# A chained 384-piece DRAM-to-DRAM transfer ahead of every embedding eviction of ScalarE

**Profiler page.** One profiled execution on the slowest core, in us unless ns is written; L12 is line 12 of the kernel. 1 busy time (PEld: TensorE's weight loads), 2 busy tenths in 40 slices (PEclk: granted clock), 3 DMA queues, 4 the chain that ended last, 5 costly groups with the idle time before them and its releaser, 6 DMA issues.

```text
span 443.6 us, 9586 instructions
## 1 busy us (share of the span) xinstructions
PE 368.3 (83%) x3895; PEld 307.2 (69%) x3895; DVE 223.2 (50%) x524; ACT 158.6 (36%) x257; POOL 250.1 (56%) x247
## 2 busy tenths in 40 slices
PE   0852977887987998799997997899987996888698
PEld 0632745676875977598875876798766875786695
DVE  2733688762776555431866546421856646210210
ACT  2230444553233345234334255124243344124243
POOL 6777577777777637773767247773767257100000
PEclk9985999999998999899998999899998999898899
DMA  7996232935464235242454144242553142032000
GB/s 196 232 267 192 79 88 77 241 98 141 107 143 105 80 81 136 73 119 56 126 126 110 41 110 111 74 117 59 127 129 107 34 122 57 20 83 34 3 3 0
DMA packets 45126, 45.52 MB, mean 103 GB/s; under 512 B 29983, under 2 KB 31527, under 8 KB 45083
## 3 DMA queue, kind: packets, MB, share of 16 engines
q1 hardware_dynamic: 35780, 27.38, 24.7%
q0 software_dynamic: 7680, 15.74, 14.0%
q10 hardware_dynamic: 1623, 1.79, 1.6%
HBM read 40.03 MB, written 4.85 MB: 101 GB/s over the span
## 4 chain that ended last, share of the span: by engine, by line
PE 61%; DMA 10%; DVE 10%; ACT 9%; SPq 6%; issue 4%; ACTq 0%; DVEq 0%
PE ps_build L721 29%; PE ps_dense L768 9%; PE ps_gram L745 8%; DMA id_raw<-ids_onehot_dram 7%; PE ps_dense L797 6%; ACT embT L555 5%; SPq L317 4%; DVE hot L445 3%; DVE table L422 2%; PE ps_gram L730 2%; ACT table L544 2%; DMA gram_dram<-gram 2%; PE ps_dense L805 1%; DVE pairT L422 1%; DMA raw<-tbl_dram 1%
## 5 line engine op out<-in xcount | busy, mean ns | idle before, releaser
L406 POOL DMA_INDIRECT rows<-tbl_dram,idx x240 | 249.3, 1039 | 127.7 <-issue 66.7
L721 PE MATMUL ps_build<-hot,table 125*128 125x512 f32 x768 | 202.8, 420 | 55.4 <-DVE hot L445 55.1
L721 PEld LDWEIGHTS ps_build<-hot,table 125*128 125x128 f32 x768 | 151.2, 203 | 96.2 <-issue 25.0
L445 DVE TENSOR_SCALAR hot<-id_raw 125x512 fp32r<-125x512 f32 x384 | 155.4, 445 | 52.1 <-PE ps_build L721 48.2
L555 ACT COPY embT<-ps_build 128x512 f32<-128x512 f32 x48 | 57.9, 1206 | 175.2 <-PE ps_build L721 168.5
L745 PE MATMUL ps_gram<-embT 128*53 128x52 f32 x1792 | 47.0, 213 | 8.0 <-ACT embT L555 5.0
L745 PEld LDWEIGHTS ps_gram<-embT 128*53 128x53 f32 x1792 | 45.2, 129 | 11.7 <-ACT embT L555 6.7
L453 DVE COPY gram<-ps_gram 117x416 f32<-117x416 f32 x28 | 16.2, 590 | 64.4 <-PE ps_gram L745 36.4
L768 PE MATMUL ps_dense<-pairT,w1p 120*128 120x256 f32 (+1 forms) x252 | 34.8, 283 | 0.0
L436 DVE TENSOR_SCALAR id_raw<-id_raw,vocab 125x512 f32<-125x512 int32 x48 | 23.8, 497 | 18.7 <-DMA id_raw<-ids_onehot_dram 18.7
L768 PEld LDWEIGHTS ps_dense<-pairT,w1p 120*128 120x128 f32 (+1 forms) x252 | 32.3, 192 | 0.0
(11 more groups left out here) (61 smaller groups left out, 126.9 us busy)
## 6 DMA issues: line engine op xcount, KB each, us to landing
id_raw<-ids_onehot_dram SPq DMA_DIRECT2D x48, 256.0 KB
raw<-tbl_dram SPq DMA_DIRECT2D x12, 448.0 KB
gram_dram<-gram SPq DMA_DIRECT2D x56, 84.5 KB
rows<-tbl_dram,idx POOLq DMA_INDIRECT x240
bot<-bottom_dram SPq DMA_DIRECT2D x7, 128.0 KB
w1p_raw<-w_pairs_dram ACTq DMA_DIRECT2D x1, 720.0 KB
raw<-tbl_dram SPq DMA_DIRECT2D x12, 52.0 KB
w2s<-w_dram ACTq DMA_DIRECT2D x1, 512.0 KB
```

The source lines that it names most:

```text
L406: nc.gpsimd.indirect_dma_start(rows[:, t % 2, s * D:(s + 1) * D], None, tables[f], bass.IndirectOffsetOnAxis(idx[:, TILES * i + t, f:f + 1 ...
L445: nc.vector.tensor_scalar(hot[0:VP, a % HOT_SLOTS, :], shifted, float(v), None, ALU.is_equal).then_inc(hot_made, 1)
L721: last = nc.tensor.matmul(bank[:, :], table[0:VP, n, bits, v * D:(v + 1) * D], hot[0:VP, a % HOT_SLOTS, :], start=(v == bits == 0), stop=( ...
```

**Timings so far.**

| What | Value |
|---|---|
| time, median of 3 runs | 445.03 us (444.73 to 446.14) |
| the profiled execution: its time, its span | 445.63 us, 443.6 us |
| granted TensorE clock, mean | 0.95 |
| busy: PE, DVE, ACT, POOL | 83%, 50%, 36%, 56% |
| DMA packets, data | 45126, 45.52 MB |
| DMA queue of ScalarE (q10) | 1623 packets, 1.6% of 16 engines |
| chain that ended last | PE 61%, DMA 10%, DVE 10%, ACT 9%, SPq 6% |
| ACT idle ahead of the hot evictions (L555), until PE | 168.5 us in 46 waits |

**Computes.**

```
e = jnp.stack([tbl_0[ids[:, 0]], ..., tbl_26[ids[:, 26]]], axis=1)      # (2048, 27, 128)
interactions = jnp.einsum('bfd,bgd->bfg', e, e)
x = interactions.reshape(B, F * F)[:, TRIL_IDX]                          # 351 pairs
h = jnp.concatenate([bottom, x, bottom], axis=1)
h = jnp.maximum(h @ W_top1 + b_top1, 0.0)                                # (607, 512)
h = jnp.maximum(h @ W_top2 + b_top2, 0.0)                                # (512, 256)
y = h @ W_top3                                                           # (256, 1)
```

**Change tried.** From block 1 on, ahead of each of the 28 hot and rows evictions of a block, ScalarE waits until all spare transfers ordered so far have landed, then orders one more, and then goes on to wait for its bank and evict it. One transfer takes 16 of the 27 ids (64 bytes) of each of the first 384 samples to a DRAM buffer that nothing reads. There are 84 of them, all of the same data; at its end ScalarE waits for the last.

```diff
+    SPARE = 384
...
+        spare_in = sem("spare_in")
...
+            def load_spare(n):
+
+                if n > 0:
+                    act.wait_ge(spare_in, 16 * n)
+                act.dma_start(spare[:, :], ids[0:SPARE, 0:16]).then_inc(spare_in, 16)
+
             def one_block(i, dense):
 
                 for use in order:
+                    if dense and use in plan:
+                        load_spare(BUILDS * (i - 1) + plan.index(use))
                     if use[0] == "hot":
                         emb_hot(i, use[1])
...
             layer3(END - 1)
+            act.wait_ge(spare_in, 16 * BUILDS * LAST)
...
+    args["spare"] = nc.dram_tensor("spare_dram", (384, 16), _mybir.dt.int32, kind="Internal").ap()
```

More of the change, by code:

```diff
@@ L54, in pair_reads, with dlrm_tower @@
     return reads
-def dlrm_tower(nc, bottom, ids, ids_onehot, tables, w_bottom_a, w_pairs, w_bottom_b, b1, w2, b2, w3, scratch, out):
+def dlrm_tower(nc, bottom, ids, ids_onehot, tables, w_bottom_a, w_pairs, w_bottom_b, b1, w2, b2, w3, scratch, spare, out):
     fp32, fp32r, i32 = mybir.dt.float32, mybir.dt.float32r, mybir.dt.int32
```

**Estimate beforehand.** It took TensorE to set the pace in blocks 1 to 3, with bursts of evictions waiting for landings. Delays of 2.2, 11.3 and 8.1 us made 21.6 a block, 65 in three, so 510 us, range 480 to 548.

**Outcome.** The kernel now needs 11.8% more time.

The changed kernel took 499.59 us (median of 10, 493.94 to 503.11) against 445.42 us for the kernel before in the same series. The ratio is 1.1182, with a 95% interval of 1.1142 to 1.1222: 54 us slower, against 65 predicted, inside the stated range.

What follows compares the result with a forecast made beforehand.

Steps and rivals of the forecast that it cites:

- this price: Ahead of each of the 84 evictions: none can begin before the transfer ordered one eviction earlier has landed.
- The four rows evictions ahead of the last pair products: Rows (3,u) in each dense block: about 2.5 us before, 10.6 with three steps and an issue, so +8.1 us.
- The stretch from the ninth rows eviction, rows (1,0), to the eviction of the eleventh hot bank, hot 10: In each dense block: eight more steps for ScalarE, hot 10 at 188.7 against 177.4, so +11.3 us.
- The delay of the fifth hot bank, hot 4: In each dense block: its eviction begins at 137.0 in place of 134.77, two steps and an issue after hot 3, +2.2 us.
- The sum of the three: The three places' delays together: 21.6 us a block, 65 us in the three dense blocks.
- The step: Wait and transfer ahead of each eviction in the dense blocks: 3.1 us, with the landing taken as 3.0.
- the landing: Time for a spare transfer of 384 pieces to land: 3.3 us under full load, taken as 3.0 in dense blocks.
- The clock: Lower granted clock behind new stalls: can add more to the time, no size given.

**Why the prediction was right, and where it was not.**

**The main cause is the wait for the landing, in bursts of evictions.** In each of blocks 1 to 3 ScalarE copies 28 PSUM banks out: 12 "hot" ones, whose embeddings TensorE builds from one-hot tiles, and 16 "rows" ones, whose gathered rows TensorE transposes. The changed kernel has ScalarE order a small DRAM-to-DRAM transfer ahead of each of these evictions, and wait first for the one before. With all 84 transfers kept and only the waits between them gone, the kernel took 448.0 us in place of 499.6, against 446.5 for the kernel before on that chip. With the transfers and waits kept only ahead of the 36 hot evictions, which stand 3.6 us apart or more, it took 447.6 us. So it is neither the 0.5 us issues nor the packets, and not the wait as such either, but a step of 2.3 us or more, from one issue to the next, put between evictions that used to follow each other after 0.6 us. The prediction named this price, and that holds.

**Where it falls on the path: right.** Three places were named in a block. The four rows evictions ahead of the last pair products were priced at 8.1 us and took 7.8, 6.6 and 4.3 in the three blocks, with the products behind them. With the transfers left out there alone, this stretch was within 0.1 us of the kernel before in every block, and the kernel took 485.4 us. The stretch from the ninth rows eviction, rows (1,0), to the eviction of the eleventh hot bank, hot 10, was priced at 11.3 and took 8.6, 10.2 and 8.6. The delay of the fifth hot bank, hot 4, was priced at 2.2 and took 1.2 to 3.9. The sum of the three was 65 us, and the time grew by 54.

**The step: 3.1 us taken, 2.8 measured on the chain, and for the wrong reasons.** This is the term that was mis-sized. The 39 transfers on the chain took 109.4 us, 2.8 each. The prediction worked the landing out from two loads of ids at the start, 1.7 us for 128 pieces and 13.2 us for 1920, as 6.4 ns a piece on top of a fixed part of 0.9 us. With 16 pieces in place of 384 the kernel still took 488.7 us, and the undisturbed step only fell from 2.38 to 1.95 us: 1.2 ns a piece, and a fixed part of nearly 2 us, of which 0.50 is the issue. The two loads had not run under the same load. These windows of the kernel before, of the small one and of the large one (the last two numbers are DMA share and GB/s), have the DMA engines nearly idle in the one and full in the other:

```profile
0.70:2.40 1.70, 0.47 (x1) 0.18 (x1) 0.15 (x1) 1.28 (x1) 0.56 (x3) 1.00 0.10 23
6.40:19.60 13.20, 7.67 (x24) 5.89 (x24) 8.35 (x17) 4.15 (x4) 10.45 (x10) 1.00 1.11 241
```

So their difference is not a price by pieces alone, and it did not hold for this transfer. How much of it is the load, and how much that those loads go to SBUF in pieces of 108 bytes, no run shows. The Trainium skill, in DMA: Bandwidth & Descriptors, section Anatomy of one DMA — SWDGE (gpsimd) path, gives about 2.0 us as the fixed cost of a DMA of that path, most of it the receipt of the write. The transfers here go by another path, issued by ScalarE, and their step of 1.95 us with 16 pieces of 64 bytes is about the same size; where in the transfer it is spent, no run here shows.

**What filled the gap between 2.34 and 2.8 was another queue.** Twenty-nine of the 39 steps on the chain took 2.34 us in the mean; ten took 2.9 to 5.7, 41.6 us together. Such steps came also with 16 pieces. They went away when each id load of SyncE, from which the one-hot tiles are made, filled 16 partitions in place of 128 (the tiles of the other partitions were then made from old ids): the changed kernel took 482.2 us and the kernel before 441.3, so that the cost of the transfers went from 54 to 41 us by the medians. So 9 to 13 us, by ratios and by medians, are chained transfers that meet id loads of 256 KB. The Trainium skill, in DMA: Bandwidth & Descriptors, section Queues, rings and completion order, says that each DMA engine goes round between the queues that have work for it and drains a packet of one before it turns to the next. These runs agree that a small transfer on ScalarE's queue shares with SyncE's; how the turns are taken they do not show. The prediction had put both, pieces and load, into one average step, and the two errors, a slope too steep and collisions not reckoned one by one, nearly cancelled. That is luck: at the undisturbed 2.34 us its own sum gives 35 us, about 480 us in all and the edge of its range; at 2.8 it gives 53.

**The clock: named as a possible addition, not reckoned.** The products of 128 matmuls behind the last rows evictions of block 1 took 6.0 us at a granted clock of 0.51, where they took 3.3 at 1.00, after a stretch in which TensorE was busy 3.85 of 7.6 us. So 2.7 of that block's 7.8 us are not the wait but its echo; in block 2 it is 1.5 of 6.6 (4.8 us in place of 3.3). With the transfers left out there, the clock of block 1 was 1.00 again. The steps alone were over-priced in this place by about 3 us: 5.1 in block 1 against 8.1. That the sum with 2.8 us comes so near to 54 is therefore in part chance as well. Over the whole kernel TensorE's busy time grew by 7.8 us for the same matmuls, and an estimate of what the lower clock cost is at most that.

**What to carry to other kernels.**

A wait that an engine meets in a burst costs by the burst's spacing and not by the engine's idle share: ScalarE was 36% busy and the kernel still lost 54 us, because its slack lay between the hot evictions and the waits bound between the rows evictions. Price a chained transfer as steps, with its fixed part (here nearly 2 of the 2.4 us) taken from a transfer in an unloaded stretch, and then add what other queues send at that time. Before a slope is drawn through two transfers, look at the DMA share behind each. If such a transfer must be there, give it its own buffer and wait late: without the waits in between the same traffic cost 0.4%.

**What the runs showed of the hardware that was not expected.**

- Sixteen pieces of 64 bytes and 384 of them differ by 0.43 us in a chained DRAM-to-DRAM transfer (1.95 against 2.38 us a step in block 1); the issue by ScalarE takes 0.50 us in both.
- A chained transfer of 1 KB took up to 4.35 us when id loads of 256 KB had just been sent, in a stretch with a DMA share of 0.94.
- 33,600 more packets, three quarters as many again as the 45,126 of the kernel before, moved its time by 0.4% when nobody waited for them.
- A stretch of 7.6 us with TensorE about half busy was followed by 6 us at a granted clock of 0.51.
